# Padded operand stacks and a reordered lead before a 128-step attention loop

### Which function is being tuned?

```python
h = _sln(hidden, w, ln_g, ln_b, Wg, bg, Wb, bb)
qkv = (h @ Wqkv.T + bqkv).reshape(B, N, num_heads, hd, 3)
q, k, v = (jnp.moveaxis(qkv[..., i], 2, 1) for i in range(3))
energy = jnp.einsum('bhqd,bhkd->bhqk', q, k)
att = jax.nn.softmax(energy, axis=-1) / D ** 0.5
out = jnp.einsum('bhqk,bhkd->bhqd', att, v)
out = jnp.moveaxis(out, 1, 2).reshape(B, N, D) @ Wp.T + bp
h1 = out + hidden
return _sln(h1, w, ln_g, ln_b, Wg, bg, Wb, bb) + h1
```

### What was edited?

The three terms of a head dimension become four: the fourth is a pad, zero on the q side and one on the k side, stored once to DRAM early in the kernel. A head then fills 64 rows, a stack is read in one transfer a side (1 MB each) instead of two (384 KB each), and the rows of ones need no transfers of their own. The maxima go to two of the pad rows. In the list of jobs the second half of the lead is reordered, unread matmuls (`wm`, `wn`) are put in, a third reduction comes ahead of the last batch's projections, and the last v job comes behind the first three energies.

```diff
-KSTK = len(TERMS) * HD
+HTERM = HROW // HD
 NPART = 2
-KFULL = KSTK + NPART
...
-SCHED += FIRST[1:] + [("h0", 1)]
+SCHED += [("pd", 0)] + FIRST[1:] + [("h0", 1)]
...
-SCHED += [("x2", 1), ("vp", 0), ("qk3", 4), ("a1", 1), ("bt", 0), ("g", 1), ("v3", 0), ("qk3", 5), ("a2", 1), ("bm", 0), ("f2", 1), ("fn", 1),
-          ("qk3", 6), ("qk3", 7), ("v3", 1), ("ex", 0), ("mx", 0), ("n3", 1), ("v3", 2), ("v3", 3), ("mx", 1)]
-EARLY = 2
+SCHED += [("x2", 1), ("vp", 0), ("qk3", 4), ("a1", 1), ("bt", 0), ("wm", 2), ("g", 1), ("wm", 2), ("qk3", 5), ("qk3", 6), ("a2", 1), ("bm", 0), ("mx", 0),
+          ("wm", 1), ("f2", 1), ("fn", 1), ("wm", 3), ("v3", 0), ("v3", 1), ("v3", 2), ("v3", 3), ("ex", 0), ("mx", 1), ("wn", 2), ("n3", 1),
+          ("qk3", 7), ("mx", 2)]
+EARLY = 3
...
 for j in range(TWO):
-    SCHED += [("v3", TWO + j), ("mx", EARLY), ("mx", EARLY + 1) if j else ("tm", 0)]
+    SCHED += [("e0", 0)] * (j == TWO - 1) + [("v3", TWO + j), ("mx", EARLY), ("mx", EARLY + 1) if j else ("tm", 0)]
     EARLY += 2 if j else 1
-SCHED += [("e0", 0)] + [("mx", n) for n in range(EARLY, LEAD)]
+assert EARLY == LEAD
...
-        DR = nc.dram_tensor("qk_terms", [B, KB, 2, P, len(TERMS), T], F32, kind="Internal").ap()
+        DR = nc.dram_tensor("qk_terms", [B, KB, 2, P, HTERM, T], F32, kind="Internal").ap()
...
+            sp.wait_ge(s_pads, 1)
+            for b in range(B):
+                for k in range(KB):
+                    for side in range(2):
+                        sp.dma_start(DR[b, k, side, :, HTERM - 1].rearrange("p (a n) -> p a n", n=P),
+                                     PADS[:, side, :].unsqueeze(1).to_broadcast([P, T // P, P])).then_inc(s_padin, 16)
...
-                    for h in range(NROW):
-                        for side in range(2):
-                            rows = slice(h * HROW, h * HROW + KSTK)
-                            sp.dma_start(STK[rows, slot(gg), side].bitcast(F32),
-                                         DR[b, k, side, r:r + GH * HD].rearrange(
-                                             "(j h d) n t -> h (d n) j t", j=JJ, h=NROW)[h]).then_inc(s_stack[gg], 16)
+                    for side in range(2):
+                        sp.dma_start(STK[:, slot(gg), side].bitcast(F32),
+                                     DR[b, k, side, r:r + GH * HD].rearrange("(j h d) n t -> (h d n) j t", j=JJ, h=NROW)
+                                     ).then_inc(s_stack[gg], 16)
...
-                        sp.dma_start(QS[KSTK + s:P:HROW, slot(gg), jj, c * HALF:(c + 1) * HALF].bitcast(F32),
+                        sp.dma_start(QS[HTERM * (s + 1) - 1:P:HROW, slot(gg), jj, c * HALF:(c + 1) * HALF].bitcast(F32),
...
+            def stack_pads(_):
+                po.memset(PADS[:, 0, :], 0.0)
+                po.memset(PADS[:, 1, :], 1.0).then_inc(s_pads, 1)
...
+            def first_probs(_):
+                act.wait_ge(s_afull, AJ[(1, "f2", TWO - 1)] + 1)
+                for e in range(NEB):
+                    act.wait_ge(s_efull, e + 1)
+                    act.activation(PB[:, 1, e, :], PA[:, e, :], ACT.Exp).then_inc(s_exp3, 1)
...
-                    rows = slice(h * HROW, h * HROW + KSTK)
+                    rows = slice(h * HROW, (h + 1) * HROW)
                     i = pe.matmul(PD[:, o + h, :], QS[rows, slot(gg), jj, q0:q0 + P],
                                   KS[rows, slot(gg), jj, kc * HALF:(kc + 1) * HALF], start=True, stop=True)
...
+            def spare(o, n):
+                for _ in range(n):
+                    pe.matmul(o, WQH[:, 0, 0, 0:P], X3[0][0][:, 0, 0:HALF], start=True, stop=True)
+
+            def spare_products(n):
+                pe.wait_ge(s_dev, sd[0])
+                spare(PD[:, 2, :], n)
+
+            def more_spare_products(n):
+                pe.wait_ge(s_mred, 1)
+                spare(PD[:, 0, :], n)
...
-                rows = slice(h * HROW, h * HROW + KFULL)
+                rows = slice(h * HROW, (h + 1) * HROW)
                 pe.matmul(PA[:, e % NEB, :], KS[rows, slot(gg), jj, kt * P:(kt + 1) * P],
                           QS[rows, slot(gg), jj, c * HALF:(c + 1) * HALF], start=True, stop=True).then_inc(s_efull, 1)
...
             def first_energies(_):
-                pe.wait_ge(s_onein[0], 16 * NROW * 2)
                 pe.wait_ge(s_vp, 2 * B)
-                for n in range(sa[0] - 4, sa[0]):
-                    evacuated(pe, *AORDER[n])
                 nmrow_in(pe, 0)
-                energy(0, 0)
-                energy(0, 1)
+                assert sa[0] % 4 == NEB and sa[0] == len(AJ) - 1
+                for j in range(NEB):
+                    evacuated(pe, *AORDER[sa[0] - NEB + j])
+                    energy(0, j)
```

More of the change, by code:

```diff
@@ L136 @@
     EARLY += 2
-assert EARLY == UNIT + 2
+assert EARLY == UNIT + 3
 for j in range(TWO):
-    SCHED += [("v3", TWO + j), ("mx", EARLY), ("mx", EARLY + 1) if j else ("tm", 0)]
+    SCHED += [("e0", 0)] * (j == TWO - 1) + [("v3", TWO + j), ("mx", EARLY), ("mx", EARLY + 1) if j else ("tm", 0)]
     EARLY += 2 if j else 1
-SCHED += [("e0", 0)] + [("mx", n) for n in range(EARLY, LEAD)]
+assert EARLY == LEAD
 AFTER = {SOLO + 2 * j + i: [(("p3a", "p3")[i], j)] for j in range(TWO - 1) for i in range(2)}
@@ L309, in build @@
             NMT = at("NMT", C20, [UNIT, NPART, P])
-            ONES = at("ONES", C20 + NPART * P, [P, 32])
             VR = at("VR", R0, [P, 2, NT * D])
@@ L353, in build @@
         EONE = sb("EONE", [P, 1])
+        PADS = sb("PADS", [P, 2, P])
         SG = sb("SG", [P, 2])
@@ L531, in build @@
         s_bp3 = sem("last_bias_row_ready")
-        s_ones = sem("ones_ready")
-        s_onein = [sem("ones_rows_in_first_slots"), sem("ones_rows_in_last_slot")]
+        s_pads = sem("stack_pads_ready")
+        s_padin = sem("stack_pads_stored")
         s_spill = [[sem(f"parts{b}_stored{u}") for u in range(NPARTS)] for b in range(B)]
@@ L553, in build @@
         s_out = sem("out_stored")
-        STACKED = 16 * NROW * 2
+        STACKED = 16 * 2
         COPIES = 2
@@ L694, in stack @@
                         parts_stored(sp, b * QJOBS + j)
-                    for h in range(NROW):
-                        for side in range(2):
-                            rows = slice(h * HROW, h * HROW + KSTK)
-                            sp.dma_start(STK[rows, slot(gg), side].bitcast(F32),
-                                         DR[b, k, side, r:r + GH * HD].rearrange(
-                                             "(j h d) n t -> h (d n) j t", j=JJ, h=NROW)[h]).then_inc(s_stack[gg], 16)
-                    loaded += 1
[L703 to L707, removed]
+                    for side in range(2):
+                        sp.dma_start(STK[:, slot(gg), side].bitcast(F32),
+                                     DR[b, k, side, r:r + GH * HD].rearrange("(j h d) n t -> (h d n) j t", j=JJ, h=NROW)
+                                     ).then_inc(s_stack[gg], 16)
+                    loaded += 1
             def store(jobs):
@@ L714, in _ @@
             store(range(QJOBS // KB))
+            sp.wait_ge(s_padin, 16 * B * KB * 2)
             stack(1)
-            sp.wait_ge(s_ones, 1)
-            ones_rows(0)
             sp.wait_ge(s_dfull, DJ[(1, "w21", NT - 1)] + 1)
@@ L720, in _ @@
             store(range(QJOBS // KB, QJOBS))
-            ones_rows(1)
             stack(NSLOT)
-            ones_rows(2)
             store(range(QJOBS, 2 * QJOBS - 2))
@@ L932, in _ @@
                  "d0": prebias_in_mlp(0, lambda b: BG[:, b, :]), "h0": normed("h0", 1e-6, rms=True), "att": att,
-                 "pr": normed("pr", 1e-6, rms=True), "d1": prebias_in_mlp(1, lambda b: BC[:, MB2, :]), "x2": x2, "vp": v_padding,
+                 "pr": normed("pr", 1e-6, rms=True), "d1": prebias_in_mlp(1, lambda b: BC[:, MB2, :]), "pd": stack_pads, "vp": v_padding,
                  "f2": normed("f2", 1e-5), "qk3": qk3, "step": step, "end": normed("end", 1e-5)})
@@ L1151, in step @@
                 m, kt = divmod(n, NT)
-                if n == 0:
-                    act.wait_ge(s_afull, AJ[(1, "f2", TWO - 1)] + 1)
                 if n >= 2:
                     act.wait_ge(s_pv, n - 1)
-                for j in range(GH):
+                for j in range(0 if n else NEB, GH):
                     if j == 3 and kt == 0 and m >= 1:
@@ L1160, in step @@
                     act.wait_ge(s_efull, e + 1)
-                    act.activation(PB[:, n % 2, j, :], PA[:, e % NEB, :], ACT.Exp).then_inc(s_exp3, 1)
+                    act.activation(PB[:, 1 - n % 2, j, :], PA[:, e % NEB, :], ACT.Exp).then_inc(s_exp3, 1)
                 if n == NSTEP - 1:
@@ L1170, in _ @@
                  "qk": qk, "att": att("att"), "az": att("az"), "x2": copied("x2", lambda b: X2T[b]), "a1": rank_rows("a1", 0), "a2": rank_rows("a2", 1),
-                 "g": g, "qk3": qk3, "step": step})
+                 "g": g, "qk3": qk3, "e0": first_probs, "step": step})
             assert all(by_dve for by_dve, _ in AE[seen[0]:])
@@ L1624, in times_v @@
```

(10 more changed lines are left out.)

### What did one profiled run look like?

The page is one execution under the profiler, slowest core; times in us unless marked ns, Lnnn a source line. Parts: engine busy times, 40 slices in busy tenths (PEclk is TensorE's granted clock), DMA queues, the critical chain, the costliest instruction groups (busy, mean ns, idle before and its releaser), DMA issues.

```text
span 865.2 us, 13610 instructions
## 1 busy us (share of the span) xinstructions
PE 826.3 (95%) x5112; PEld 537.7 (62%) x5112; DVE 672.6 (78%) x1139; ACT 479.8 (55%) x874; POOL 237.7 (27%) x377
## 2 busy tenths in 40 slices
PE   6999999999999999999988999999999999999994
PEld 3668888988997998887866634333333333343342
DVE  7998667878658578556438989999999999999377
ACT  4746232143432443333546477888888888878760
POOL 4433512203002103111333701333333333333311
PEclk9999999999999999999989989999999999999997
DMA  8713132110000000000388700505050515000111
GB/s 309 265 50 98 50 100 100 50 52 2 1 1 1 2 1 1 1 1 1 146 149 220 294 2 3 94 21 97 24 98 24 94 23 93 21 21 21 27 36 62
DMA packets 30918, 57.43 MB, mean 66 GB/s; under 512 B 7228, under 2 KB 15152, under 8 KB 30850
## 3 DMA queue, kind: packets, MB, share of 16 engines
q1 hardware_dynamic: 25924, 50.69, 21.5%
q0 software_dynamic: 4928, 5.86, 2.9%
HBM read 39.26 MB, written 14.91 MB: 63 GB/s over the span
## 4 chain that ended last, share of the span: by engine, by line
PE 82%; DVE 9%; ACT 5%; issue 2%; POOL 1%; DMA 1%; SPq 0%; DVEq 0%; ACTq 0%
PE PA L1614 15%; PE PA L1625 15%; PE PD L1381 10%; PE PA L1359 9%; PE PD L1585 7%; PE PA L1470 5%; PE PD L1439 4%; PE PA L1426 3%; PE PD L1684 2%; DVE NMX L2156 2%; PE PA L1536 2%; PE PA L1300 2%; PE PA L1547 1%; PE PA L1460 1%; DVE ST L1782 1%
## 5 line engine op out<-in xcount | busy, mean ns | idle before, releaser
L2156 DVE TENSOR_REDUCE NMX<-PD 128x2 f32<-128x1024 f32 x256 | 301.4, 1221 | 27.7 <-PE PD L1585 23.1
L1161 ACT ACTIVATE R<-PA 128x512 f32<-128x512 f32 x512 | 267.2, 603 | 72.5 <-PE PA L1614 70.9
L1614 PE MATMUL PA<-STKR 50*128 50x512 f32 x512 | 183.7, 450 | 2.2 <-ACT R L1161 0.9
L1614 PEld LDWEIGHTS PA<-STKR 50*128 50x128 f32 x512 | 82.3, 186 | 149.9 <-ACT R L1161 137.1
L1585 PE MATMUL PD<-STKR 48*128 48x512 f32 x512 | 146.4, 450 | 2.0 <-DVE NMX L2156 2.0
L1092 ACT ACTIVATE R<-PA,VEC 128x512 f32<-128x512 f32 x64 | 43.6, 689 | 97.1 <-PE PA L1359 84.6
L1381 PE MATMUL PD<-WHR,HSR 128*128 128x256 f32 x512 | 95.0, 285 | 0.5 <-DVE HSR L2002 0.5
L1381 PEld LDWEIGHTS PD<-WHR,HSR 128*128 128x128 f32 x512 | 82.1, 191 | 5.7 <-issue 1.6
L1359 PE MATMUL PA<-XSR,WHR 128*128 128x512 f32 x256 | 80.9, 397 | 4.2 <-issue 2.0
L2001 DVE CAST HSR<-R 128x512 fp32r<-128x512 f32 x64 | 28.3, 442 | 60.0 <-ACT R L1092 60.0
L1585 PEld LDWEIGHTS PD<-STKR 48*128 48x128 f32 x512 | 60.6, 185 | 19.8 <-DVE NMX L2156 10.1
(11 more groups left out here) (319 smaller groups left out, 1289.5 us busy)
## 6 DMA issues: line engine op xcount, KB each, us to landing
STKR<-qk_terms SPq DMA_DIRECT2D x32, 384.0 KB, 8.8
R<-in_l_w SPq DMA_DIRECT2D x8, 1024.0 KB, 5.1
qk_terms<-PARTS SPq DMA_DIRECT2D x16, 512.0 KB, 4.0
W<-in_w SPq DMA_DIRECT2D x4, 1024.0 KB, 10.6
qk_terms<-PARTS SPq DMA_DIRECT2D x16, 256.0 KB, 3.9
S<-row_reciprocals POOLq DMA_DIRECT2D x56, 64.0 KB, 2.2
X<-in_x SPq DMA_DIRECT2D x4, 512.0 KB, 8.6
XT<-S POOLq DMA_DIRECT2D x56, 32.0 KB, 1.8
```

What stands on the lines that cost most here:

```text
L1161: act.activation(PB[:, n % 2, j, :], PA[:, e % NEB, :], ACT.Exp).then_inc(s_exp3, 1)
L1614: pe.matmul(PA[:, e % NEB, :], KS[rows, slot(gg), jj, kt * P:(kt + 1) * P], QS[rows, slot(gg), jj, c * HALF:(c + 1) * HALF], start=True, s ...
L2156: ve.tensor_reduce(out, PD[:, o:o + NROW, :], axis=AX_X, op=ALU.max, negate=True).then_inc(s_mred, 1)
```

### What were the times without the change?

| what | value |
|---|---|
| median of 3 runs | 864.97 us (859.72 to 867.54) |
| profiled execution, its time / its span | 867.05 us / 865.2 us |
| TensorE busy, share of the span | 826.3 us (95%) |
| VectorE busy | 672.6 us (78%) |
| ScalarE busy | 479.8 us (55%) |
| granted TensorE clock, 440 to 470 us | 0.83 |
| granted TensorE clock, 490 to 500 and 500 to 510 us | 0.95 and 0.71 |
| granted TensorE clock, 510 to 540 us | 1.00 |
| share of time in which the DMA engines are busy, 440 to 490 us | 0.87 to 0.96 |

### What did the forecast say?

In the lead, between the second MLP and the 128 attention steps, VectorE was taken to set the pace. The terms, 3.6 + 2.3 - 1, gave about 5 us saved and 860 us, range 853 to 866.5.

### Faster or slower?

Faster: a run takes 0.74% less time than it did.

| | before | after |
|---|---|---|
| median of 20 runs | 866.29 us (859.72 to 869.42) | 860.03 us (858.28 to 862.19) |
| span of the profiled execution | 865.2 us | 857.9 us |
| from the end of the second MLP to the last copy of value sums (ScalarE) | 412.2 us (434.35 to 846.57) | 406.9 us (433.94 to 840.79) |

The ratio is 0.9926, with a 95% interval of 0.9914 to 0.9938: 6.3 us faster.

A forecast was written before the change was run, and what follows sets the result against it.

The forecast's parts named there:

- The queue of reductions starts some 3.6 us earlier: In the lead: moving v jobs and one more reduction ahead lets reduction 3 begin near 465.8 instead of 469.4, about 3.6 us.
- The first steps run at full clock and save 2.3 us: At the first attention steps: unread matmuls and energies issued before the last v job should hold the clock, saving about 2.3 us.
- The unread matmuls: In the lead: they fall into waits and, with the early energies, should hold the clock; together about 2.3 us.
- The stacks: a third more bytes to move, and a third stack that holds up the stores behind it, minus 1 us: In the lead's transfers: two of 1 MB replace four of 384 KB, the third stack waits for a later job; costs 1 us.
- the strongest way to the other side: In the lead: first stack lands after the early reduction asks, stores block bank releases; 6 us beyond what is won, about 871 us.
- The steady steps cost nothing more with 64 rows: In the steady attention steps: shapes in columns stay, so 48 or 50 rows becoming 64 should cost nothing.

### Why was the prediction right, and where its reasons were not?

The time was forecast as 860 us, about 5 us less than the 864.97 us that the kernel before had on record, and it came out at 860.03 us. That the two meet so closely is luck: timed again, the kernel before takes 866.29 us, so the gain is 6.3 us, and the sum missed it in two places, a cost of 1 us that isn't there and 1.5 us at the end of the kernel that it didn't have.

**The main cause is the shorter lead, from the end of the second MLP to the first steps, and it needs both halves of the change: the new order starts the row-maximum reductions and the steps earlier, and the faster stacks keep the DMA queue from taking that back.** With the new order but the old stacks the kernel took 866.93 us, with the new stacks but the old order 865.5 us, against 867.04 us for the kernel before beside them; both together gain 6.3 us (860.03 against 866.29). Read from one trace each, the stretch that holds the lead and the steps (from the end of the MLP to the last copy of value sums) and the tail behind it add up to the measured gains within 1 us:

| kernel | lead and steps, us | tail, us | gain of the medians, us |
|---|---|---|---|
| before | 412.2 | 18.6 | |
| changed | 406.9 | 17.1 | 6.3 |
| new order, old stacks | 413.4 | 17.2 | 0.1 |
| new stacks, old order | 411.6 | 18.6 | 1.5 (not clear of noise) |
| changed, stacks in four transfers a set | 410.6 | 17.9 | 3.3 |
| changed, without unread matmuls | 408.1 | 17.2 | 5.7 |
| changed, last v job back ahead of the energies | 405.7 | 17.2 | 7.4 |
| changed, one reduction back to the end of the lead | 408.7 | 17.1 | 5.6 |

- *The queue of reductions starts some 3.6 us earlier.* Right in size, in part by luck: counted from 0, reduction 5 begins at 468.14 us instead of about 471.7. The way there was only half foreseen. The v jobs that stood before the next products are gone from there, as said. But the inputs also came earlier, which was not foreseen: the second half of the last normalisation on VectorE takes 1.38 us instead of 3.28, since two GpSimd subtractions that ran beside it are now elsewhere. With the old order and the new stacks it took 3.28 us still, beside the same subtractions. The Trainium skill, in "SBUF — State Buffer", section "Who interferes with whom", says that GpSimd shares a pair of VectorE's ports and that the later one waits; the trace agrees (the four instructions took 1.9 us more beside 2.53 us of GpSimd work, all of it in the two that ran beside a subtraction, 1.36 and 1.35 us). Against it, a group of q products ran at a low clock and took 2.81 us instead of 1.6, so that reduction 3, the one for which the forecast named 3.6 us, came 5.5 us early and was followed, behind reduction 4, by a gap of 1.86 us.
- *The first steps run at full clock and save 2.3 us.* Right in size: from the first to the third group of value products the lead over the kernel before grows from 3.4 us (500.04 against 496.65) to 5.7 us (507.58 against 501.86). Wrong in the reason. I had put it to the unread matmuls and to the energies ahead of the last v job. With that v job put back ahead of the energies the kernel took 859.68 us and the first steps still ran at a granted clock of 1.00; without the unread matmuls it was also 1.00 there. Part of the loss came back when one reduction was put back from the early lead to its end (0.65 and 0.50 granted, the first value products at 1.86 us, 861.88 us in all), and also when the old stacks were put back alone (0.64 and 0.51, 1.68 us). Before, TensorE issued two short products per reduction there and waited for VectorE between them. That this wait sets the clock is not shown, and the cause stays open: both of these kernels also waited for stores, but the one with four transfers a set, which waited 11.00 us for a store, had 1.00 in its first steps.
- *The unread matmuls.* They do hold the clock, some 50 us ahead of the steps: without them it was 0.83 between 450 and 460 us, and the four v jobs took 7.5 us instead of 5.9. The time was then 861.38 us, 1.35 us more by the medians, within the intervals.
- *The stacks: a third more bytes to move, and a third stack that holds up the stores behind it, minus 1 us.* This is the step that failed. It cost nothing: the bytes grow by a third, but the rate grows from 166 to 402 GB/s, so a set lands sooner, and though ScalarE does wait 4.76 us for the stores behind the third stack, that wait is on no chain. The prediction went by a landing time of 8.8 us, which it read as that of a set and which is the median of a single transfer, of which a set had four, and by the bytes; it did not ask why the transfers moved at 166 GB/s with the DMA engines busy all the time. With the new order and the old stacks that same wait was 8.75 us, on the chain, and took the whole gain. That is one half of what I had named as the strongest way to the other side (stores that block the release of banks); the other half, a first stack that lands too late, did not occur, and the time was 866.93 us and not 871. The term should have been a condition of the gain and not a deduction. Nor do fast stacks alone end the wait: with one reduction put back to the end of the lead, so that the q and k products come earlier, it was 9.36 us, on the chain.
- *The reason for the rate.* Padding to 64 rows but reading a set in four transfers of half the partitions gave 225 GB/s and 864.15 us; one transfer a side over all 128 partitions gave 402 GB/s. The Trainium skill, in "SBUF — State Buffer", sections "Door 1: The DMA port swizzle" and "Can I just issue two DMAs to hit both halves?", states that 64 partitions reach half of the ports and that two transfers to the two halves serialise. The trace agrees in the rates (225 against 402). 48 rows move at 166 GB/s, 0.74 of the rate of 64, so that a set takes as long without the padding as with it. Why that is so is not separated here: the row pitch in DRAM changed with them, from 12 to 16 KB.
- *The steady steps cost nothing more with 64 rows.* Right: the energies take 446 ns after and 450 before, and eight steps take 21.15 us in both (from copy to copy of value sums).
- *The tail.* The forecast had no term for it. It is 1.5 us shorter (18.6 us before, 17.1 after), and the trace shows where: eight matmuls there take 1.97 us at a granted clock of 1.00 instead of 3.65 at 0.54. With the new order and the old stacks they took 1.97 as well, with the new stacks and the old order 3.65, and with the changed kernel's stacks read in four transfers a set 2.91 at 0.64. The two kernels with the old order had the low clock there, and those with the new order 1.00, but for the last one; why is not shown.

The sum, in the traced pair from the end of the MLP on: 3.6 - 0.4 (the MLP ended that much earlier) + 2.3 = 5.5 us, where the stretch to the last copy shrank by 412.2 - 406.9 = 5.3. The spans differ by 7.3: these 5.3, the 0.4 of the MLP and the 1.5 of the tail.

One rival to the plain reading, that work was moved out of the way, was not tested: the gain goes along with the granted clock of whole executions. Thirty-four runs of the kernel before had mean clocks of 0.980 to 0.993, and their time falls with the clock (867.84 to 869.80 us at 0.980); the changed kernel's twenty had 0.991 to 0.996. At 0.991 to 0.993 the two are alike: 860.06 to 862.52 us before (six runs), 859.9 to 862.19 after (seven). So the change may be worth mainly what it gives the clock, with what were the quick runs of the kernel before now the rule; this is not shown. Of the 7.3 us of the traced pair, the 2.3 of the first steps and the 1.5 of the tail stand where the clock differs. Which stretches kept their clock in the quick runs of the kernel before is not known, as its only trace is of a run of 867.05 us. The clock is not all: the new order with the old stacks took 864.46 and 865.24 us at 0.992, where the changed kernel took 860.71 and 861.03.

### What carries over to other kernels?

Before a transfer is scaled by its bytes, its rate should be compared with that of other transfers in the same trace: the same engines, busy all the time, moved 166 GB/s in one stretch and 402 in another, and one transfer over all 128 partitions was worth a third more bytes. A change of order that asks for buffers earlier should be tried together with what sets when they come free; here each half alone gained nothing that is clear of noise. A wait that no chain shows, here 4.8 us, can be the next limit once the rest is faster: with the products moved earlier it was 9.4 us, and on the chain. And where the time of one kernel varies with its granted clock, two kernels are best compared at the same clock as well as by their medians.

### What did the runs show of the hardware?

- The busy share of the DMA engines does not tell how fast they move: it was 1.00, 1.04 and 1.02 at 166, 225 and 402 GB/s, for transfers into 48, 64 and 128 partitions.
- A slow stack delays the stores queued behind it. From the issue of the third stack to the moment when ScalarE may write again took 10.6 us in the changed kernel, 15.3 with the stack in four transfers of 64 partitions and 14.5 with 48 rows. It is not the stack alone: with the fast stack and one reduction put back to the end of the lead it was 12.1.
- Four VectorE normalisations of 128x256 took 1.38 us alone and 3.28 us beside two GpSimd subtractions of 128x512; two of the four took the added time, 1.36 and 1.35 us each.
- The same eight matmuls took 1.97 us at a granted clock of 1.00, 2.91 at 0.64 and 3.65 at 0.54.
